# Graph attention on one core: the running maximum fetches whole rows, which are kept in DRAM in edge order and read back in blocks for the attention; the scatter of the edge order stands after those fetches

## What was changed

The DRAM table of nodes now holds 276 words a row: the 264 f32 of the attention and, behind them, the 24 bf16 of the running maximum. The running maximum fetches whole rows of this table into the ring of 16 chunks and transposes the last 12 words of each. The SyncE queue writes each group of four fetched chunks to a DRAM buffer `fetched`, and reads it back, group by group in the same order, into the same ring for the attention; the indirect fetches of the attention are gone. All 392 scatters stand behind the fetches of the running maximum. TensorE's loop over the running maximum has a body of 16 chunks where it had 8.

```diff
-        h_table = nc.dram_tensor("h_table", (NT * NL, HW), f32).ap()
-        s_table = nc.dram_tensor("s_table", (NT * NL, 3 * H), bf16).ap()
+        h_table = nc.dram_tensor("h_table", (NT * NL, RW), f32).ap()
+        fetched = nc.dram_tensor("fetched", (T1 // G, P, G * RW), f32).ap()
...
+            for g in range(T1 // G):
+                for u in range(G * (g % 4), G * (g % 4) + G):
+                    sp.wait_ge(gath_h[u], 16 * (g // 4 + 1))
+                sp.dma_start(fetched[g, :, :], four_rows(g % 4)).then_inc(kept[g % 4], 16)
+            for q in range(4):
+                sp.wait_ge(kept[q], 16 * (T1 // (4 * G)))
+            sp.wait_ge(turned, T1 + 8)
+            for g in range(T1 // G):
+                if g >= 4:
+                    sp.wait_ge(hp_ready, G * g + G)
+                sp.dma_start(four_rows(g % 4), fetched[g, :, :]).then_inc(loaded[g % 4], 16)
...
+            pool.wait_ge(h_out, 32)
+            pool.wait_ge(sort_done, 2)
+            for n in range(T1):
+                if n >= 4 * G and n % G == 0:
+                    pool.wait_ge(kept[n // G % 4], 16 * (n // (4 * G)))
+                    pool.wait_ge(turned, n - 4 * G + G + 8)
+                fetch(ring[:, n % (4 * G), :], h_table, idx1[:, n:n + 1], gath_h[n % (4 * G)])
+
             pool.wait_ge(pads_out, 16)
             pool.wait_ge(spot_ready, 1)
-            for c in range(BEFORE):
-                send(c)
-
-            pool.wait_ge(s_out, 16)
-            pool.wait_ge(sort_done, 2)
-            for n in range(T1):
-                if n >= 8 and n % G == 0:
-                    pool.wait_ge(turned, n + G)
-                fetch(sring[:, n % 8, :], s_table, idx1[:, n:n + 1], gath[n % 8])
-
-            pool.wait_ge(h_out, 16)
-            for n in range(T1):
-                if n >= 4 * G and n % G == 0:
-                    pool.wait_ge(hp_ready, n + G)
-                fetch(ring[:, n % (4 * G), :], h_table, idx1[:, n:n + 1], gath_h[n % (4 * G)])
-
-            for c in range(BEFORE, C0):
+            for c in range(C0):
                 send(c)
...
                 if k == 0:
                     dve.wait_ge(adc_done, G * g + 2 * G)
-                    for u in range(G * q, G * q + G):
-                        dve.wait_ge(gath_h[u], 16 * (i + 1))
+                    dve.wait_ge(loaded[q], 16 * (i + 1))
                     tt(z[0], ring[:, G * q:G * q + G, D:HW], adc[:, :, 0:H], ALU.add).then_inc(vs, 1)
```

More of the change, by code:

```diff
@@ L26 @@
 XW = D + 2 * H
+RW = HW + 3 * H // 2
 Y = D + 1
@@ L30 @@
 GAP = NL // 2
-BEFORE = 32
 BOTH = 32 + NT
@@ L132, in build_program @@
         prod = place(2 * D).rearrange("p (c f) -> p c f", c=2)
-        stab = place(NT * 3 * H // 2).bitcast(bf16).rearrange("p (t k) -> p t k", t=NT)
+        stab_words = place(NT * 3 * H // 2)
+        stab = stab_words.bitcast(bf16).rearrange("p (t k) -> p t k", t=NT)
         place_oh = place(6 * (P // 2)).bitcast(f16).rearrange("p (u s) -> p u s", u=6)
@@ L140, in build_program @@
         nbig = place(G * P // 2).bitcast(bf16).rearrange("p (u n) -> p u n", u=G)
-        sring = place(8 * 3 * H // 2, 0).bitcast(bf16).rearrange("p (u k) -> p u k", u=8)
-        asT = place(2 * P // 2).bitcast(bf16).rearrange("p (u e) -> p u e", u=2)
+        asT = place(2 * P // 2, 0).bitcast(bf16).rearrange("p (u e) -> p u e", u=2)
         mx = place(8 * H).rearrange("p (u h) -> p u h", u=8)
@@ L156, in build_program @@
         scaled = upper[:, 0:2 * G * HW].rearrange("p (u f) -> p u f", u=2 * G)
-        ring = upper[:, 2 * G * HW:6 * G * HW].rearrange("p (u f) -> p u f", u=4 * G)
+        ring = upper[:, 2 * G * HW:2 * G * HW + 4 * G * RW].rearrange("p (u f) -> p u f", u=4 * G)
         SLOTS = PAIRS
@@ L215, in build_program @@
         tab_ready = sem("tab_ready")
-        h_out, s_out = sem("h_out"), sem("s_out")
-        gath = [sem(f"gath{u}") for u in range(8)]
+        h_out = sem("h_out")
+        kept, loaded = [sem(f"kept{q}") for q in range(4)], [sem(f"loaded{q}") for q in range(4)]
         gath_h = [sem(f"gath_h{u}") for u in range(4 * G)]
@@ L273, in _ @@
             sp.wait_ge(product_out, NT)
-            sp.dma_start(node_rows(h_table), Hn[:, :, 0:HW]).then_inc(h_out, 16)
+            sp.dma_start(node_rows(h_table[:, 0:HW]), Hn[:, :, 0:HW]).then_inc(h_out, 16)
             sp.wait_ge(tab_ready, 1)
-            sp.dma_start(node_rows(s_table), stab).then_inc(s_out, 16)
+            sp.dma_start(node_rows(h_table[:, HW:RW]), stab_words.rearrange("p (t k) -> p t k", t=NT)).then_inc(h_out, 16)
             def weights(d, name):
@@ L284, in _, with four_rows @@
             weights(0, "L1_gnn_Wf")
+            def four_rows(q):
+                return ring[:, G * q:G * q + G, :].rearrange("p u f -> p (u f)")
+            for g in range(T1 // G):
[9 more added lines that the diff above has]
+                sp.dma_start(four_rows(g % 4), fetched[g, :, :]).then_inc(loaded[g % 4], 16)
             sp.wait_ge(xn_ready, PART)
@@ L578, in turn @@
             def turn(i, u):
[L579 to L582, removed]
+                pe.wait_ge(gath_h[u], 16 * (i + 1))
+                if not (isinstance(i, int) and 4 * G * i + u < 2):
+                    pe.wait_ge(ast_ready, 4 * G * i + u - 1)
+                pe.transpose(PS[0:3 * H, 4 + u % 2, 0:P // 2].bitcast(bf16), ring[:, u, HW:RW].bitcast(bf16), identb[:, :]).then_inc(turned, 1)
             def values(i, u):
-                pe.wait_ge(noh_ready, 8 * i + u + 1)
-                pe.wait_ge(max_taken, 8 * i + u + 1)
+                pe.wait_ge(noh_ready, 4 * G * i + u + 1)
+                pe.wait_ge(max_taken, 4 * G * i + u + 1)
                 for b in range(2):
                     mm(PS[:, (u % 2) * 2 + b, :], noh[:, u % 4, :], nbig[:, :, :].rearrange("p a b -> p (a b)"), start=True, stop=False)
-                pe.wait_ge(ast_ready, 8 * i + u + 1)
+                pe.wait_ge(ast_ready, 4 * G * i + u + 1)
                 for h in range(H):
@@ L594, in values, with sixteen @@
                 last.then_inc(v_done, 1)
[L596 to L605, removed]
+            def sixteen(i, last=False):
+                for u in range(4 * G):
+                    if u < 4 * G - 1:
                         turn(i, u + 1)
-                    else:
+                    elif not last:
                         turn(i + 1, 0)
                     values(i, u)
[L610 to L613, removed]
+            turn(0, 0)
+            sixteen(0)
+            with pe.Fori(1, T1 // (4 * G) - 1) as i:
+                sixteen(i)
+            sixteen(T1 // (4 * G) - 1, last=True)
             pe.wait_ge(shift_ready, 1)
```

## The computation

```python
h = (x @ W).reshape(n, HEADS, OUT_DIM)
a_src = jnp.einsum('nhc,hc->nh', h, att_src)
a_dst = jnp.einsum('nhc,hc->nh', h, att_dst)
e = jax.nn.leaky_relu(a_src[src] + a_dst[dst], NEG_SLOPE)
m = jax.ops.segment_max(e, dst, num_segments=n)          # the running maximum
e = jnp.exp(e - m[dst])
denom = jax.ops.segment_sum(e, dst, num_segments=n)
alpha = e / (denom[dst] + 1e-16)
out = jax.ops.segment_sum(h[src] * alpha[:, :, None], dst, num_segments=n)   # the attention
...
proj = jnp.einsum('ni,rio->rno', feat, W)                # second layer, forward, then backward
m = proj[etypes, src_idx] + bias
return segment_sum(m * norm_per_edge[:, None], dst_idx, num_segments=n)
```

## Where the time went without the edit

| | |
|---|---|
| time, median of 3 runs | 3004.18 us (3004.14 to 3004.56) |
| the profiled execution, its time and its span | 3002.05 us, 3000.1 us |
| busy share of the span | PE 84%, DVE 64%, ACT 26%, POOL 67% |
| POOL indirect fetches from h_table, 416 | 407.9 us busy, 981 ns each |
| POOL indirect fetches from s_table, 416 | 392.2 us busy, 943 ns each |
| POOL scatters to order_table, 392 | 395.9 us busy, 1010 ns each |
| chain that ended last | PE 29%, POOL 23%, issue 22%, DVE 12%, DMA 8% |

### Profiler output for the unedited kernel

One profiled execution on the slowest core, in us unless ns is written; L12 is line 12 of the kernel. 1 busy time (PEld: TensorE's weight loads), 2 busy tenths in 40 slices (PEclk: granted clock), 3 DMA queues, 4 the chain that ended last, 5 costly groups with the idle time before them and its releaser, 6 DMA issues.

```text
span 3000.1 us, 50174 instructions
## 1 busy us (share of the span) xinstructions
PE 2516.5 (84%) x11184; PEld 1419.4 (47%) x11185; DVE 1930.2 (64%) x5572; ACT 767.8 (26%) x2123; POOL 2002.9 (67%) x2080
## 2 busy tenths in 40 slices
PE   5899799999978798886789992999999978777771
PEld 2433455555555576665334441555555533333430
DVE  6599899999998777777730000445555555555557
ACT  0499444444421111111233330222222200000000
POOL 2230577777767777777777777777777767777771
PEclk7899999999989978887899996999999967777775
DMA  1100200000024334434434441676666743333333
GB/s 57 48 0 0 59 5 5 5 5 5 5 49 105 105 105 105 106 106 72 144 130 149 150 148 51 199 206 203 205 203 204 191 97 105 105 104 105 105 103 62
DMA packets 165840, 293.86 MB, mean 98 GB/s; under 512 B 55826, under 2 KB 74628, under 8 KB 165764
## 3 DMA queue, kind: packets, MB, share of 16 engines
q0 software_dynamic: 85760, 168.17, 24.1%
q1 hardware_dynamic: 80004, 124.76, 11.5%
HBM read 180.77 MB, written 112.00 MB: 98 GB/s over the span
## 4 chain that ended last, share of the span: by engine, by line
PE 29%; POOL 23%; issue 22%; DVE 12%; DMA 8%; DVEq 4%; ACT 1%; ACTq 0%; POOLq 0%
PE PS L494 28%; POOL order_table L348 12%; POOL WR L344 10%; DMA WR<-y_table,rows_of 4%; DMA WR<-h_table,idx 3%; DVE arena L907 2%; DVE M L915 2%; DVEq L241 2%; DVE X L734 1%; DVE arena L731 1%; DVE WR L1002 1%; DVE WR L731 1%; DVEq L915 1%; ACT arena L405 1%; PE PS L623 1%
## 5 line engine op out<-in xcount | busy, mean ns | idle before, releaser
L494 PE MATMUL PS<-WR,arena 128*128 128x512 f32 (+2 forms) x3216 | 1196.4, 505 | 108.0 <-DVE WR L1002 73.2
L344 POOL DMA_INDIRECT WR<-y_table,rows_of x832 | 790.2, 950 | 277.1 <-issue 208.9
L494 PEld LDWEIGHTS PS<-WR,arena 128*128 128x128 f32 (+1 forms) x3216 | 530.4, 179 | 610.1 <-issue 290.4
L494 PE MATMUL PS<-WR 128*128 128x257 f32 (+2 forms) x1724 | 617.2, 470 | 198.7 <-DMA WR<-y_table,rows_of 141.9
L1093 DVE TENSOR_TENSOR ACC<-ACC,PS 128x257 f32 x816 | 346.3, 424 | 496.9 <-PE PS L494 486.6
L494 PEld LDWEIGHTS PS<-WR 128*128 128x128 f32 (+2 forms) x1724 | 340.6, 218 | 521.8 <-DMA WR<-y_table,rows_of 368.1
L344 POOL DMA_INDIRECT arena<-s_table,idx x416 | 392.2, 943 | 280.3 <-DVEq L902 139.0
L348 POOL DMA_INDIRECT order_table<-load,spot x392 | 395.9, 1010 | 239.7 <-issue 127.3
L907 DVE TENSOR_REDUCE arena<-PS 128x8 f32<-128x1024 f32 x416 | 506.2, 1222 | 11.4 <-PE PS L494 11.3
L494 PE MATMUL PS<-arena 128*128 128x128 bf16 (+2 forms) x4260 | 475.4, 258 | 35.1 <-DVE arena L907 27.6
L344 POOL DMA_INDIRECT WR<-h_table,idx x416 | 407.9, 981 | 135.8 <-issue 105.1
(11 more groups left out here) (167 smaller groups left out, 1669.3 us busy)
## 6 DMA issues: line engine op xcount, KB each, us to landing
y_table<-ACC SPq DMA_DIRECT2D x200, 256.0 KB, 2.0
y_table<-WR SPq DMA_DIRECT2D x200, 256.0 KB, 2.8
WR<-y_table,rows_of POOLq DMA_INDIRECT x832, 3.1
arena<-s_table,idx POOLq DMA_INDIRECT x416, 2.3
WR<-h_table,idx POOLq DMA_INDIRECT x416, 2.8
order_table<-load,spot POOLq DMA_INDIRECT x392
WR<-L_gnn_Wf SPq DMA_DIRECT2D x2, 2048.0 KB, 11.4
WR<-L_gnn_Wb SPq DMA_DIRECT2D x2, 2048.0 KB, 12.4
```

The source lines that it names most:

```text
L344: pool.indirect_dma_start(out=to, out_offset=None, in_=table, in_offset=bass.IndirectOffsetOnAxis(ap=column, axis=0)).then_inc(done, 16)
L494: return pe.matmul(*args, **kw)
```

## Forecast, written ahead of the run

The prediction took VectorE to bound the running maximum and POOL's issue the attention. From 3004 us it took 100 (attention) and 45 (scatters) and added 5 (running maximum): about 2864 us, range 2835 to 2900 us.

## Timing with the edit

The edit saved 4.8% of the run time.

The changed kernel takes 2859.14 us (median of 4 runs, 2856.57 to 2860.36) against 3004.16 us before, a ratio of 0.9516 with a 95% interval of 0.95 to 0.9533. The profiled execution spans 2856.6 us, 143.5 us less than before.

What follows compares the result with a forecast made beforehand.

Steps and rivals of the forecast that it cites:

- The attention, forecast at 100 us: Attention stage: without POOL's 416 fetches, chunks take about 400 us instead of about 517; 100 us counted as gain.
- The discount of 17 us: Attention stage: only 100 of the 117 us were counted; the 400 us held only if TensorE keeps up.
- the 117 us: Attention stage: full expected gain, 416 chunks in about 400 us at VectorE's 0.96 us each, instead of about 517 us.
- The scatters, forecast at 45 us: Ahead of the first forward sum: scatters run beside the attention, TensorE's 53.47 us idle shrinks to about 9, gaining 45 us.
- The running maximum, forecast at a loss of 0 to 10 us: Running maximum: whole rows cost POOL little more, block writes run on DMA queues behind the ring; loss 0 to 10 us.
- The sum: Whole kernel: 3004 - 100 - 45 + 5, about 2864 us, with the later stages unchanged.
- the gap: TensorE's idle time between forward products and first forward sum: 53.47 us before, about 9 us expected to remain.
- The rival way to a slower kernel: Running maximum: block writes delay fetches, 1.7 us a chunk instead of 1.28, losing 175 us, about 3034 us; chance of slower 0.04.

## Review

### Why the prediction was right in the sum, and wrong in one step

The main cause of the measured gain of 145 us: POOL's 416 indirect fetches, one every 1.28 us, set the pace of the attention, and block reads on the DMA queues replace them. The attention fell from 546.2 to 425.9 us, 120.3 us. With whole rows fetched early but fetched again by POOL for the attention, the kernel took 3003.9 us and the attention 546.8 us: the gain comes from taking POOL's fetches out of the attention, not from the wider rows.

The attention, forecast at 100 us. The step was: POOL's issue of 1.28 us a chunk sets the pace, and VectorE alone could go at 0.96 us, as seen while the ring was still filled ahead; 117 us, of which 100 were counted in case TensorE did not keep up. It kept up: four groups took 15.32 us late in the stage, 3.83 us each, and its granted clock was 1.00 there, where it had been 0.84 while it waited for rows. The discount of 17 us was not needed. The two lengths behind the 117 us were both too low: the forecast set 517 us against 400 us, but 416 chunks at 1.28 us are 532 us, and the groups of the attention took 532 us before (881.4 to 1413.4 us) and 412 us after (905.8 to 1317.4 us). The errors nearly cancel in the difference.

The scatters, forecast at 45 us. The step was: put beside the attention they end before the forward products do, so TensorE's idle time of 53.47 us ahead of the first forward sum shrinks to about 9 us. It shrank to 4.58 us, 48.9 us gained. With 360 of the 392 scatters put back behind the attention, and all else as changed, the kernel took 2923.9 us, 64.7 us more than with the change, and TensorE waited 71.66 us. Their place is worth more than the old gap, since a shorter attention would have left the end of the scatters even later than that of the products. Beside the attention they cost nothing: it took 425.4 us with only 32 of them and 425.9 us with scatters from start to end.

The running maximum, forecast at a loss of 0 to 10 us. This step failed: it grew by 23.9 us. The step looked for trouble where fetches could come late, judged the block writes harmless because they run on the DMA queues behind a ring of 16 chunks, and priced POOL, whose fetches indeed cost no more (945 against 943 ns). (Of POOL's 0.34 us of idle time a fetch in the kernel before, only 0.23 us was issue, where the forecast had 0.3 us; the rest was waiting for TensorE.) What it left out is that VectorE loads four tile numbers into registers once in four chunks, and that such a load can take longer while a block write runs. From 500 to 855 us its median went from 0.965 to 1.197 us, its longest to 2.207 us, and the step that folds a chunk's maximum into its tile waits for it. All 104 loads of the stage together grew by 23.6 us, as much as the stage. With one wait that moves the same writes between the loads, the loads were back at 0.964 us, the running maximum at 532.9 us, and the kernel took 2837.8 us. In the kernel before, the same number and size of writes, added and placed onto the loads, made them 1.589 us long (median) and the time 3069.0 us, 65.7 us more; placed between the loads, they cost nothing (3003.4 us). Wide fetches without writes cost nothing either.

The sum, 2864 against 2859.1 us measured, is nearer than its terms: the running maximum was about 19 us too good, the attention 20 us and the gap 4 us too bad. That the total came so near is luck, since these errors cancel; it does not confirm the terms, and the stages have to be laid side by side.

The rival way to a slower kernel was block writes that delay the fetches until a chunk takes 1.7 us. The writes did slow the running maximum, but through VectorE's register loads and to 1.34 us a chunk (555.6 us over 415 steps).

On the register loads, two statements of the Trainium skill bear. Its page "SBUF — State Buffer", in "Who interferes with whom", says "DMA never contends with a compute engine". For arithmetic the traces agree: the reductions took 1222 ns before and 1220 ns beside the writes. For a load into the engine's registers they do not agree with it, since 0.965 us became 1.589 us when a write ran alongside, and the measurement decides. The page "Runtime: NRT & Kernel Launch" of the Trainium skill, in "Instruction fetch mechanics", puts a register load at about 200 ns for each register, over uncached AXI; it tells of loads from HBM, and here the numbers lie in SBUF. Four numbers in 0.965 us, and eight in 1.842 us at the least, 0.23 to 0.24 us each, come near that in the running maximum; four in 0.344 us in the attention do not. That the load and the write meet on such a path is a guess: no run here shows where they meet.

### What to carry to other kernels

When one engine's instruction issue sets the pace of a stage, look for another stage in which a different engine sets the pace: issue there what both stages need, and bring it back in blocks. Read what the freed stage can do from the stretch where its buffers were still filled ahead, and multiply pace by count for both sides of the comparison. Before adding bulk DMA out of SBUF to a stage, look at the queue of the engine that bounds it for register loads: time the writes so that they fall between them. An experiment that adds a cost must also meet what it is meant to disturb; check the overlap in its trace before a null result is believed.

### What the runs showed of the hardware

- A register load of four numbers by VectorE that began about 0.34 us into a DMA of 552 KB from SBUF to DRAM took 1.59 us instead of 0.96 us; the write itself lasted about 1.55 us, and the load ended about 0.4 us after it (load 606.64 to 608.23 us, write 606.30 to 607.85 us, in the kernel before with writes added onto its loads). DMA into SBUF had no such effect: wide fetches at 112 GB/s left the loads at 0.964 us, and in the changed kernel's attention, where blocks are read back into SBUF, the loads had a median of 344 ns against 343 ns before.
- The same load of four numbers takes 0.96 us in the running maximum and 0.34 us in the attention, in both kernels; why was not tried. Nor was it tried whether the reading of SBUF or the writing to DRAM delays the loads, or only the part of a write that reads the partition of these numbers.
- Scatters of POOL (1003 ns each) beside a full VectorE and TensorE did not slow the attention: 425.4 us with 32 of them, 425.9 us with scatters from start to end.
